# A recurrence of 64 steps: bias additions, transposes and gate order rearranged, loop written out

## The chip, the cores and the metric

The kernel runs on one core of one Trainium2 chip. The metric is the device time of one execution in microseconds, the median of several. A core has five engines that run side by side and wait for each other by semaphores: TensorE (matmuls and transposes), VectorE, ScalarE, GpSimd and SyncE, which here issues most of the DMAs. Matmul results land in PSUM; everything else lives in SBUF, and GpSimd works here on SBUF alone.

## What is computed

A GRU runs over 64 time steps; its output is added to the input, and the sum goes through one transformer block whose normalizations and gates are conditioned on a vector. The change touches only the GRU part.

```python
def cell(h, x):                      # x: [64, 512] at one step, h: [64, 512]
    gi = x @ W_ih + b_ih             # [64, 1536]
    gh = h @ W_hh + b_hh
    i_r, i_z, i_n = jnp.split(gi, 3, axis=-1)
    h_r, h_z, h_n = jnp.split(gh, 3, axis=-1)
    r = jax.nn.sigmoid(i_r + h_r)
    z = jax.nn.sigmoid(i_z + h_z)
    n = jnp.tanh(i_n + r * h_n)
    h_new = (1.0 - z) * n + z * h
    return (h_new, h_new)
x = x + gru(cond, x)                 # 64 steps, batch 64, width 512
x = x + transformer_block(x, cond)   # adaptive layer norm, attention, feed-forward
```

All of it is in float32. The kernel gets float32 accuracy from matmuls on rounded operands: each operand is split into a high part (the rounded value) and a low part (the rest), and three products hi x hi, hi x lo, lo x hi are added.

## The kernel before

`recurrence` keeps all GRU weights in SBUF, as high and low halves (`wih_hi`, `wih_lo`, `whh_hi`, `whh_lo`). Steps go in pairs, p = 0 to 31, with d = 0 for the even and d = 1 for the odd step, s = 2p + d. The state h is 64 rows of 512; it is folded to 128 partitions of 256 columns, so that VectorE's elementwise work uses all partitions. `fold(c)` gives the partitions and columns of half c.

One step runs like this.

- TensorE multiplies the transposed state `hT` with the recurrent weights. `hT` holds, for each of four chunks k of 128, 64 columns of the high part and 64 of the low part, so one matmul gives hi and lo rows at once: rows 0 to 63 of the result belong to the high part, 64 to 127 to the low part. `project_h` (L445) does this for gates R and N (512 columns each, banks `ps_gate_r`, `ps_gate_n`) and for the first half of Z (256 columns, `ps_gate_z`); twelve shorter matmuls (L500) give the second half of Z in the bank `ps_hT`. Each result sets `s_gate`.
- VectorE adds the two row halves and the input part: `t_r` and `ar` for gate R, `t_n` and `hn` for N, `t_z` and two `az` for Z. ScalarE makes r, n and z of them (`r_t`, `n_t`, `z_t`). VectorE makes `m_t` = hn * r, `an` = m_t + gi_n, then `dd` = h - n, `e_t` = dd * z, h = e_t + n. The order of its instructions is written out: t_r, ar, t_n, hn, t_z, m_t, az (first half), an, az (second half), dd, e_t, h.
- When h is there, TensorE turns it: two transposes (`turn_h`, L426) into one bank, `ps_hT`. ScalarE copies all 256 columns to the high part (`take_hT`, L247), VectorE subtracts to get the low part (`take_hT_lo`, L321), and gate R of the next step starts when both are there.

The input part x W_ih is made one pair ahead (`project_x`, L436): 36 matmuls per pair for both steps together, spread over the time in which VectorE and ScalarE work on the state. 15 of them follow the Z matmuls in an even step and 3 its transposes of h; 15 and 3 in an odd step likewise. An even step begins with four transposes of the next pair's x (`turn_x`). ScalarE copies the results out of PSUM (`take_gi`, L253): gi_n and gi_z at the start of an even step, before its sigmoid of r, eight copies; gi_r in an odd step after the sigmoid of r, two copies. GpSimd then adds the biases in place (`add_bias`, L195), for both steps of the pair one after the other: gi_r in the odd step, gi_n and gi_z after the odd step's state. It also makes `xh` = x + h, which SyncE stores to DRAM.

The order on each engine is that of the program. There is a loop (`Fori`) over pairs 1 to 30 on each engine, with pairs 0 and 31 (on SyncE also 30) outside; semaphore values in it come from the loop register. The transformer behind it is written out without loops. It starts when the recurrence has stored all its rows.

## Time and profile before

| what | us |
|---|---|
| device time, median of 3 runs | 3258.19 (3254.68 to 3258.64) |
| profiled execution: device time | 3258.04 |
| profiled execution: span of the trace | 3256.3 |
| TensorE busy | 3108.6 (95%) |
| VectorE busy | 1575.9 (48%) |
| ScalarE busy | 1020.1 (31%) |
| GpSimd busy | 509.3 (16%) |
| mean granted clock of TensorE | 0.987 of full speed |

The device time has 1.74 us around the span of the trace. Busy shares are means over stages with different limits; a gain has to be read in the stage where it falls. Matmuls are pipelined: one of 512 columns is shown 0.39 us long, but the next starts 0.23 us after it. So their starts, not their lengths, tell how fast TensorE goes.

### The profile page before, as it was taken

The numbers are of one execution on the slowest core, as the hardware profiler recorded it, in microseconds if no ns is written. First come the engines' busy times: TensorE is split into PE (matmuls) and PEld (weight loads), VectorE is DVE, ScalarE is ACT, GpSimd is POOL, SyncE is SP. The second block draws the span as 40 slices with busy tenths as digits, with TensorE's granted clock in tenths as the row PEclk, the third lists the DMA queues.
The fourth block names the chain that finished last, engine by engine and source line by source line (L and its number), as shares of the span: only waits on it lengthen the run. The fifth ranks groups of instructions, "written<-read, shape, count | busy, mean of one in ns | idle before, by whom it ended". The sixth has DMA issues, their size and how long they took to land.

```text
span 3256.3 us, 45391 instructions
## 1 busy us (share of the span) xinstructions
PE 3108.6 (95%) x17680; PEld 2567.3 (79%) x17680; DVE 1575.9 (48%) x2496; ACT 1020.1 (31%) x1715; POOL 509.3 (16%) x665
## 2 busy tenths in 40 slices
PE   6999999996999999999999999999999999999999
PEld 5777777875788877878888788788887878888787
DVE  4666666664433345353333634433345353333632
ACT  3333333332322223332222333322223332222332
POOL 1323333231000022040000401200022040000402
PEclk9999999998999999999999999999999999999999
DMA  6111111112211122231110322311122231111321
GB/s 198 35 35 32 35 34 37 35 32 63 84 30 49 46 65 88 78 113 53 56 43 30 108 81 61 117 33 47 45 65 88 78 114 53 54 43 34 100 78 59
DMA packets 155531, 205.99 MB, mean 63 GB/s; under 512 B 24944, under 2 KB 90992, under 8 KB 155376
## 3 DMA queue, kind: packets, MB, share of 16 engines
q1 hardware_dynamic: 142752, 202.04, 20.4%
q10 hardware_dynamic: 12624, 1.75, 0.4%
q8 instruction: 114, 1.87, 0.2%
q14 instruction: 41, 0.34, 0.0%
HBM read 178.30 MB, written 25.43 MB: 63 GB/s over the span
## 4 chain that ended last, share of the span: by engine, by line
issue 65%; POOL 6%; DMA 2%; PE 2%; SPq 0%; POOLq 0%; ACT 0%; DVE 0%; DVEq 0%
PE ps_u L1211 2%; POOL y L1001 2%; DMA gt<-gate_dram 1%; POOL y L975 1%; POOL rstd L989 1%; POOL y L1004 1%; DMA res_dram<-xr 1%; POOL y L978 1%; POOL shift_by L992 0%; POOL veps L985 0%; POOL xr L995 0%; POOL less_mean L986 0%; DMA kT<-gate_dram 0%; SPq L891 0%; DMA xr<-res_dram 0%
## 5 line engine op out<-in xcount | busy, mean ns | idle before, releaser
L1211 PE MATMUL ps_u<-xnT_hi,wq_hi 128*128 128x512 f32 x1024 | 410.8, 401 | 17.6 <-DVE xnT_lo L1200 17.6
L1211 PE MATMUL ps_u<-xnT_hi,wq_lo 128*128 128x512 f32 x1024 | 401.9, 393 | 0.0
L1211 PE MATMUL ps_u<-xnT_lo,wq_hi 128*128 128x512 f32 x1024 | 401.2, 392 | 0.0
L1067 ACT CAST at_hi<-ps_pv 128x512 fp32r<-128x512 f32 x128 | 68.5, 587 | 604.6 <-PE ps_pv L1296 604.6
L1211 PE MATMUL ps_u<-wo_hi,at_hi 128*128 128x512 f32 x640 | 251.3, 393 | 6.3 <-DVE at_lo L1131 6.2
L975 POOL TENSOR_TENSOR y<-y,gt 128x512 f32<-128x512 f32 x24 | 32.6, 1360 | 1420.6 <-DVE y L1150 1395.9
L1105 DVE TENSOR_TENSOR v<-ps_u,bv 128x512 f32<-128x512 f32 x128 | 88.4, 690 | 333.5 <-PE ps_u L1211 333.5
L1211 PE MATMUL ps_u<-wo_hi,at_lo 128*128 128x512 f32 x640 | 249.3, 389 | 0.0
L1211 PE MATMUL ps_u<-wo_lo,at_hi 128*128 128x512 f32 x640 | 249.1, 389 | 0.0
L1211 PEld LDWEIGHTS ps_u<-xnT_hi,wq_hi 128*128 128x128 f32 x1024 | 193.9, 189 | 61.3 <-issue 14.2
L1211 PEld LDWEIGHTS ps_u<-xnT_hi,wq_lo 128*128 128x128 f32 x1024 | 193.7, 189 | 42.2
L1211 PEld LDWEIGHTS ps_u<-xnT_lo,wq_hi 128*128 128x128 f32 x1024 | 194.4, 190 | 38.6
L1150 DVE TENSOR_TENSOR y<-ps_u,y 128x512 f32<-128x512 f32 x192 | 131.9, 687 | 190.4 <-PE ps_u L1211 190.0
L1046 ACT ACTIVATE v<-ps_u,f1b 128x512 f32<-128x512 f32 x128 | 88.3, 689 | 378.3 <-PE ps_u L1211 378.3
L1211 PE MATMUL ps_u<-xnT_hi,wk_hi 128*128 128x512 f32 x512 | 205.9, 402 | 0.0
L1211 PE MATMUL ps_u<-wv_hi,xnT_hi 128*128 128x512 f32 x512 | 202.8, 396 | 0.0
L1211 PE MATMUL ps_u<-xnT_hi,wk_lo 128*128 128x512 f32 x512 | 200.5, 392 | 0.0
L1211 PE MATMUL ps_u<-wv_hi,xnT_lo 128*128 128x512 f32 x512 | 199.8, 390 | 0.0
L1211 PE MATMUL ps_u<-wv_lo,xnT_hi 128*128 128x512 f32 x512 | 199.7, 390 | 0.0
L1211 PE MATMUL ps_u<-xnT_lo,wk_hi 128*128 128x512 f32 x512 | 199.4, 389 | 0.0
L1031 ACT ACTIVATE kT<-ps_u,qkvb 128x512 f32<-128x512 f32 x128 | 88.2, 689 | 186.9 <-PE ps_u L1211 186.9
L1031 ACT ACTIVATE qT<-ps_u,qkvb 128x512 f32<-128x512 f32 x128 | 88.2, 689 | 186.1 <-PE ps_u L1211 184.1
(169 smaller groups left out, 6653.0 us busy)
## 6 DMA issues: line engine op xcount, KB each, us to landing
raw<-in_L_cond_qkv_w_dram SPq DMA_DIRECT2D x96, 512.0 KB, 3.6
raw<-in_L_cond_ffn_w_dram SPq DMA_DIRECT2D x64, 512.0 KB, 3.6
xr<-res_dram SPq DMA_DIRECT2D x64, 256.0 KB, 2.9
raw<-in_L_cond_out_w_dram SPq DMA_DIRECT2D x32, 512.0 KB, 3.7
x_res<-in_x_dram SPq DMA_DIRECT2D x128, 64.0 KB, 2.2
res_dram<-xh SPq DMA_DIRECT2D x128, 64.0 KB, 2.0
gt<-gate_dram SPq DMA_DIRECT2D x64, 128.0 KB, 3.1
res_dram<-xr SPq DMA_DIRECT2D x32, 256.0 KB, 2.1
```

Of the source, the lines that this page charges most:

```text
L975: nc.gpsimd.tensor_tensor(y[:, t, :], y[:, t, :], gt[n2 % 2][:], ALU.mult).then_inc(s_gated, 1)
L978: nc.gpsimd.tensor_tensor(y[:, t, :], y[:, t, :], xr[n % 2][:], ALU.add).then_inc(s_x2, 1)
L989: nc.gpsimd.tensor_tensor(rstd[b][:], veps[:], mhalf[:], ALU.pow).then_inc(s_rstd, 1)
L1001: nc.gpsimd.tensor_tensor(y[:, t, :], y[:, t, :], kT[1][:, t % FIN, :], ALU.mult).then_inc(s_end_gated, 1)
L1004: nc.gpsimd.tensor_tensor(y[:, t, :], y[:, t, :], qT[1][:, t % FIN, :], ALU.add).then_inc(s_end, 1)
L1031: nc.scalar.activation((qT, kT)[w][hf][:, hd, :], bank(st)[:], ACT.Identity, bias=qkvb[:, w * H + q * HQ + hd:w * H + q * HQ + hd + 1]).th ...
L1046: nc.scalar.activation(v_sb[n % 2][:], bank(st)[:], ACT.Gelu, bias=bias)
L1067: nc.scalar.copy(to[:, :, s, :], ps_pv[s][:].rearrange("p (x t) -> p x t", t=T)).then_inc(s_at_hi, 1)
L1105: nc.vector.tensor_tensor(v_sb[t % 2][:], bank(st)[:], bv[:], ALU.add).then_inc(s_dve_took, 1)
L1150: done_y = nc.vector.tensor_tensor(y[:, t, :], bank(st)[:], bias[:] if first else y[:, t, :], ALU.add)
L1211: last = nc.tensor.matmul(bank(st)[:], a(ha, k), w(hw, k), start=(k == 0 and i == 0), stop=(k == KC - 1 and i == 2))
```

## The change

The recurrence is rewritten. What differs in the work:

- GpSimd adds the biases of one step at a time, right behind xh of the step before. `gi_r` has two buffers per step of the pair (by the parity of p), so that ScalarE can copy it before the sigmoid of r in the odd step.
- VectorE's order: m_t and an come before t_z and the two az, which set `s_az` once.
- `turn_h` writes the two halves of h's transpose to two banks (the second one to the first columns of `ps_gate_z`) and signals each; the copy and the subtraction are done half by half; `project_h` takes the chunks in the order 0, 2, 1, 3, and in gate R waits for the halves one by one.
- The semaphores `s_gi_raw` and `s_gi` are split by gate; VectorE waits for the biases in every step. TensorE waits for the copy of each gate before it overwrites its bank.
- Before step 0 ScalarE copies out only gate R; N and Z come in step 0, behind the transfers of the `ada` biases.
- The loops over pairs are written out as 64 steps on each engine.

The diff, cut:

```diff
-        bias_r, bias_r_hh = sb("bias_r", [P, D]), sb("bias_r_hh", [P, D])
...
-        gi_r = [sb(f"gi_r{d}", [P, D]) for d in range(2)]
+        gi_r = [[sb(f"gi_r{i}{d}", [P, D]) for d in range(2)] for i in range(2)]
...
-        ps_hT_v = ps_hT[:, 0:HD].rearrange("p (i c b) -> p i c b", i=2, c=2)
+        ps_hT = [t[:, 0:P].rearrange("p (c b) -> p c b", c=2) for t in (ps_hT0, ps_gate[Z])]
...
-        ps_z = [ps_gate[Z][:, 0:HD], ps_hT[:, HD:D]]
+        ps_z = [ps_gate[Z][:, 0:HD], ps_hT0[:, HD:D]]
...
+            def add_bias(g, s):
+
+                p, d = s // 2, s % 2
+                pool.wait_ge(s_gi_raw[g], p + 1)
+                if g == R:
+                    gi, bias = gi_r[p % 2][d][B:2 * B, :], bias_r[B:2 * B, :]
+                else:
+                    gi, bias = (gi_n[d][:], bias_n[:]) if g == N else (gi_z[d][:], bias_z[:])
+                nc.gpsimd.tensor_tensor(gi, gi, bias, ALU.add).then_inc(s_gi[g], 1)
...
+            add_bias(R, 0)
+
+
+            for s in range(T):
+                pool.wait_ge(s_gi[R], s + 1)
+                if s:
+                    pool.wait_ge(s_gi[Z], s)
+                    add_res(s - 1)
+                    pool.wait_ge(s_xh, s)
+                if s % 2 == 0:
+                    add_bias(R, s + 1)
+                    pool.wait_ge(s_gi[R], s + 2)
+                add_bias(N, s)
+                pool.wait_ge(s_gi[N], s + 1)
+                add_bias(Z, s)
+                if s % 2 == 1 and s + 1 < T:
+                    pool.wait_ge(s_gi[Z], s + 1)
+                    add_bias(R, s + 1)
...
-            def take_hT():
-                nc.scalar.copy(hT_v[:, :, :, 0:B], ps_hT_v).then_inc(s_hT_hi, 1)
+            def take_hT(n):
+                for i in range(2):
+                    act.wait_ge(s_htr, 2 * n + i + 1)
+                    nc.scalar.copy(hT_v[:, i, :, 0:B], ps_hT[i]).then_inc(s_hT_hi, 1)
...
-            for g in (R, N, Z):
-                act.wait_ge(s_gi_mm, g + 1)
-                take_gi(g)
+            take_gi(R, 0)
...
+            for s in range(T):
+                p, d = s // 2, s % 2
+                if d == 0:
+                    if p + 1 < PAIRS:
                         act.wait_ge(s_xtr, p + 2)
...
                         take_xT()
...
+                    take_gi(N, p)
+                    take_gi(Z, p)
+                elif p + 1 < PAIRS:
+                    take_gi(R, p + 1)
+                act.wait_ge(s_ar, s + 1)
+                nc.scalar.activation(r_t[:], ar[:], ACT.Sigmoid).then_inc(s_r, 1)
+                act.wait_ge(s_an, s + 1)
+                nc.scalar.activation(n_t[:], an[:], ACT.Tanh).then_inc(s_n, 1)
+                act.wait_ge(s_az, s + 1)
+                nc.scalar.activation(z_t[:], az[:], ACT.Sigmoid).then_inc(s_z, 1)
+                if s + 1 < T:
+                    take_hT(s + 1)
...
+            def take_hT_lo(n):
+                for i in range(2):
+                    dve.wait_ge(s_hT_hi, 2 * n + i + 1)
...
+                dve.wait_ge(s_r, s + 1)
+                dve.wait_ge(s_hn, s + 1)
+                nc.vector.tensor_tensor(m_t[:], hn[:], r_t[:], ALU.mult).then_inc(s_m, 1)
+                dve.wait_ge(s_gi[N], s + 1)
+                dve.wait_ge(s_m, s + 1)
+                nc.vector.tensor_tensor(an[:], m_t[:], gi_n[d][:], ALU.add).then_inc(s_an, 1)
+
+                dve.wait_ge(s_gate, 4 * s + 3)
+                dve.wait_ge(s_gi[Z], s + 1)
+                nc.vector.tensor_tensor(t_z[:], ps_z[0][B:2 * B, :], gi_z[d][B:2 * B, :], ALU.add)\
+                    .then_inc(s_tz, 1)
+                dve.wait_ge(s_tz, s + 1)
+                nc.vector.tensor_tensor(az[0:B, :], ps_z[0][0:B, :], t_z[:], ALU.add)
+                dve.wait_ge(s_gate, 4 * s + 4)
+                nc.vector.tensor_tensor(az[B:2 * B, :], ps_z[1][0:B, :], gi_z[d][0:B, :], ALU.add).then_inc(s_az, 1)
...
             def turn_h(d):
-                for i in range(2):
-                    last = nc.tensor.transpose(ps_hT[:, i * P:(i + 1) * P], h[d][:, i * P:(i + 1) * P], ident[:])
-                last.then_inc(s_htr, 1)
+                for i, to in enumerate((ps_hT0, ps_gate[Z])):
+                    nc.tensor.transpose(to[:, 0:P], h[d][:, i * P:(i + 1) * P], ident[:]).then_inc(s_htr, 1)
...
+            def project_h(g, s):
+                to, n_cols = (ps_z[0], HD) if g == Z else (ps_gate[g][:], D)
+                for k in (0, 2, 1, 3):
+                    if g == R and k < 2:
+                        pe.wait_ge(s_hT_hi, 2 * s + k + 1)
+                        pe.wait_ge(s_hT_lo, 2 * s + k + 1)
...
-            body(0)
-            with pe.Fori(1, PAIRS - 1) as p:
-                body(p)
-            body(PAIRS - 1, last=True)
```

`add_res(s)` is the old xh addition of step s in a function of its own. `project_z` holds the twelve short matmuls of Z's second half. The matmuls of the input projection stand where they stood.

## Rows read from the trace of the kernel before

**Rows 1.** Busy time by stretches: us, PE, PEld, DVE, ACT, POOL, clock, DMA share.
```profile
46.63:757.00 710.37, 675.91 (x3623) 562.55 (x3623) 484.84 (x974) 244.21 (x592) 219.05 (x249) 1.00 0.14 37
...
830.00:3256.00 2426.00, 2371.45 (x13762) 1957.71 (x13760) 1045.54 (x1458) 741.55 (x1079) 275.58 (x376) 0.99 0.22 66
```

**Rows 2.** Who waits on TensorE, 40 to 760 us: total, times, longest.
```profile
PE ps_hT L428 <- DVE h L409: 24.4, 32, 1.6
PE ps_gate_r L449 <- DVE hT L322: 10.1, 32, 0.3
PE ps_gi_r L440 <- ACT xT_hi L251: 6.0, 1, 6.0
```

**Rows 3.** Timeline of TensorE, steps 616 to 635 us: start, length, operation.
```profile
620.79 0.39 PE L440 MATMUL ps_gi_n<-wih_hi,xT_lo 128*128 128x512 f32 x1
621.03 0.38 PE L428 MATMUL ps_hT<-ident,h 128*128 128x128 f32 x2
...
621.71 0.40 PE L440 MATMUL ps_gi_n<-wih_hi,xT_lo 128*128 128x512 f32 x1
622.42 0.47 PE L449 MATMUL ps_gate_r<-whh_hi,hT 128*128 128x512 f32 x1 [0.32 <-DVE hT L322]
...
628.36 0.28 PE L500 MATMUL ps_hT<-whh_hi,hT 128*64 128x256 f32 x1
...
631.67 0.39 PE L440 MATMUL ps_gi_z<-wih_hi,xT_lo 128*128 128x512 f32 x1
632.80 0.44 PE L428 MATMUL ps_hT<-ident,h 128*128 128x128 f32 x2 [0.73 <-DVE h L409]
...
633.54 0.39 PE L440 MATMUL ps_gi_z<-wih_hi,xT_lo 128*128 128x512 f32 x1
633.77 0.60 PE L433 MATMUL ps_xT<-ident,x_pair 128*128 128x128 f32 x4
634.25 0.47 PE L449 MATMUL ps_gate_r<-whh_hi,hT 128*128 128x512 f32 x1
```

**Rows 4.** Timeline of VectorE in the same two steps.
```profile
616.20 0.85 DVE L381 TENSOR_TENSOR hn<-ps_gate_n,t_n 64x256 f32<-64x256 f32 x2
...
617.54 0.43 DVE L391 TENSOR_TENSOR m_t<-hn,r_t 128x256 f32<-128x256 f32 x1
...
620.30 0.43 DVE L409 TENSOR_TENSOR h<-e_t,n_t 128x256 f32<-128x256 f32 x1
...
627.08 0.85 DVE L381 TENSOR_TENSOR hn<-ps_gate_n,t_n 64x256 f32<-64x256 f32 x2
627.96 0.43 DVE L387 TENSOR_TENSOR t_z<-ps_gate_z,gi_z 64x256 f32<-64x256 f32 x1
628.42 1.00 DVE L391 TENSOR_TENSOR m_t<-hn,r_t 128x256 f32<-128x256 f32 x1
...
629.79 1.06 DVE L395 TENSOR_TENSOR an<-m_t,gi_n 128x256 f32<-128x256 f32 x1
...
632.32 0.42 DVE L409 TENSOR_TENSOR h<-e_t,n_t 128x256 f32<-128x256 f32 x1
```

**Rows 5.** Timeline of GpSimd in the same two steps.
```profile
615.45 1.44 POOL L203 TENSOR_TENSOR gi_z<-gi_z,bias_z 128x256 f32<-128x256 f32 x2 [0.16 <-ACT gi_z L262]
...
627.84 2.72 POOL L203 TENSOR_TENSOR gi_r<-gi_r,bias_r 64x512 f32<-64x512 f32 x2 [6.14 <-ACT gi_r L258]
```

**Rows 6.** Timeline of ScalarE and VectorE behind the transposes of h.
```profile
621.44 0.37 ACT L248 CAST hT<-ps_hT 128x256 fp32r<-128x256 f32 x1 [1.80 <-PE ps_hT L428]
...
621.85 0.42 DVE L322 TENSOR_TENSOR hT<-ps_hT,hT 128x256 fp32r<-128x256 f32 x1 [1.12 <-ACT hT L248]
```

**Rows 7.** Groups by shape, 60 to 757 us: total busy us, mean ns of one.
```profile
L258 ACT COPY gi_r<-ps_gi_r 64x512 f32<-64x512 f32 x61 | 35.5, 581 | 1.1
...
L367 DVE TENSOR_TENSOR t_r<-ps_gate_r,gi_r 64x512 f32<-64x512 f32 x61 | 42.3, 693 | 90.0 <-PE ps_gate_r L449 90.0
```

**Rows 8.** Timeline of ScalarE's queue before step 0.
```profile
39.20 5.92 ACTq L284 DMA_DIRECT2D adab_gate<-in_L_cond_ada_b_dram  x2
```

325 lines of the change are left out of this document (122 added, 203 removed).

## The prediction, made before the changed kernel had run

> **What bounds the kernel now.** I read the busy time by stretches first. The recurrence takes 710.4 us from the first projection of the loop to the last pair of steps, and in it TensorE is busy 675.9 us, 95%, at a granted clock of 1.00; the transformer behind it takes the other 2426 us, is not touched by the change, and has TensorE busy 98% at 0.99 [rows 1]. So TensorE sets the pace in both, and of the 710 us only what TensorE does not fill can be won. The second view is who TensorE waits for in the recurrence: three entries, 24.4 us for the new state h (32 times), 10.1 us for the transposed state hT (32 times), 6.0 us once for xT_hi at the start [rows 2]. Thirty-two is one per pair of steps, so the two steps of a pair differ, and the third view must be the timeline of one pair, engine by engine.
>
> On TensorE, an even step ends with a projection matmul at 620.79 and the transposes of h at 621.03: 0.24 us, near its ordinary pitch (633.54 to 633.77 is 0.23), no wait. An odd step ends with the matmul at 631.67 and the transposes at 632.80, where 631.90 was the free slot: 0.90 us lost [rows 3]. (The wait view says 0.73 because it counts from the modelled end of a 0.39 us matmul, not from its pitch of 0.23.) After the transposes three matmuls of the input projection run. Out of an even step gate R then starts at 622.42, where 621.71 + 0.23 = 621.94 was free: 0.48 lost. Out of an odd step four transposes of x stand in between (633.77, 0.60 long) and gate R starts at 634.25, with no wait marked [rows 3].
>
> Why the odd step is late stands on VectorE. From the end of hn to the end of h the even step takes 617.05 to 620.73, 3.68 us, the odd one 627.93 to 632.74, 4.81 us [rows 4]. m_t takes 0.43 in the even step and 1.00 in the odd one, and an takes 1.06. In that time GpSimd runs its two bias additions on gi_r (627.84 to 630.56); in the even step the last of its additions, on gi_z, run from 615.45 to 616.89 and are over before m_t at 617.54 [rows 4, 5]. t_z, which reads PSUM and one SBUF tile, runs under the same gi_r additions in 0.43, undisturbed; only the operations with both inputs in SBUF are held [rows 4, 5].
>
> **The change, part by part.** The sum is made against the profiled execution: span 3256.3, device time 3258.04, which is 0.15 under the median of three, 3258.19.
>
> (1) Bias additions behind the new state. GpSimd now does xh right when h is there, then the biases: in an odd step gi_n and gi_z (one half each), then gi_r of the next step; in an even step gi_r for the odd step, then gi_n and gi_z as soon as ScalarE has copied them out. The same eight operations per pair. In the odd step xh, gi_n and gi_z need about 3 x 0.72 = 2.2 us from h on (0.72 is half of the 1.44 for two [rows 5]; xh has the same shape), so GpSimd is free at 620.73 + 2.2 = 622.9. ScalarE takes the copies of gi_r now before the sigmoid of r and directly behind hT, possible because gi_r has a second buffer: hT is out at about 622.0, two copies of 0.58 [rows 6, 7] end at 623.2, and one addition of 2.72 / 2 = 1.36 at 624.6, almost four microseconds before m_t (628.42). In the even step ScalarE's order is unchanged, gi_n and gi_z come when they came, with half the work. So m_t of the odd step falls to its even 0.43, an falls likewise, and h ends 3.68 after hn: at 627.93 + 3.68 = 631.61 in place of 632.74. The slot is 631.90, the latency from h to the transposes 0.06 (632.74 to 632.80), so the wait is gone with 0.23 in hand. What is late next is TensorE itself. Gain: 31 odd steps (all but the last pair's, which has no projections), 31 x 0.90 = 27.9 us. At the low end, if only the marked 0.73 comes back, 22.6. The wait of step 0, the 1.6 in rows 2, has another cause and stays.
>
> (2) m_t and an now stand ahead of t_z and both az. The same operations stand between hn and dd, so the sum stays, tanh starts earlier, the sigmoid of z and dd start when they did. Queued behind an on VectorE are t_z, az, az, then dd; their gate results are old by then (the last z matmul starts at 628.36 [rows 3] and is needed by the second az, at about 629.7). VectorE waits for s_gi of N and Z in each step; GpSimd gave both long before. I put zero here. Cover: the 0.23 us in hand. Beyond it every 0.1 us costs 0.1 on each of 62 steps, 6.2 us.
>
> (3) Transposing in halves. Today hT costs transposes, one ScalarE copy (621.44, 0.37), one VectorE subtraction (621.85, 0.42), then 0.15 to gate R: 1.39 us from 621.03 [rows 3, 6]. Half widths: ScalarE's copies of 256 and 512 columns take 0.37 and 0.581, 0.21 per 256 columns, so 128 columns fewer save 0.11; VectorE's t_r with 512 columns takes 0.693 and t_z with 256 takes 0.43, so 128 fewer save 0.13 [rows 4, 6, 7]. The first half also need not wait for the second transpose: four transposes take 0.60, two 0.38, so one costs 0.11 [rows 3]. First half ready: 1.39 - 0.11 - 0.13 - 0.11 = 1.04 after the transposes' start, 622.07 for 622.42. Gate R begins with chunks 0 and 2, four matmuls, 0.9 us; the second half is ready about 0.3 us behind the first and is covered. Gain 0.35 us where nothing else is in between: the starts of 31 odd steps, of step 62 (no x transposes in the last pair) and of step 63: 33 x 0.35 = 11.6 us. Bounds: 0.07 if a half costs nearly what a whole does (2.3 us), 0.48 if the wait goes altogether (15.8 us); I take the middle one because it goes by widths that these engines show. Out of an odd step the x transposes fill the time: 633.77 plus four of about 0.11 is 634.21 against 634.25, so 0 to 0.04, at most 1.2 us; I take 0. The second semaphore wait inside gate R is satisfied when TensorE reaches it: nothing.
>
> (4) Unrolling. Same instructions, constants for register values. TensorE's back edge lies between the matmul at 633.54 and the x transposes at 633.77: 0.23, the ordinary pitch, so the loop costs TensorE nothing today [rows 3]. Straight-line code runs at the same density through all of the transformer at 98% busy [rows 1], so I put zero. The Trainium skill, "Runtime: NRT & Kernel Launch", Instruction fetch mechanics, says that a taken branch out of the fetched window stalls the engine and favours full unrolling; by that alone unrolling would bring a gain of its own. The trace does not bear it out at this back edge, so it stands below as a rival with little chance.
>
> (5) Start. In step 0 TensorE waits 6.0 us for xT_hi [rows 2], which ScalarE writes only after issuing eight small transfers, the last two of which took 5.92 us from 39.20 [rows 8]. The change issues them after two copies (R) instead of ten (R, N, Z); the eight others, of 256 columns, were 8 x 0.37 = 3.0 us. xT_hi may come 0 to 3.0 us earlier; but those copies now stand before the sigmoid of r in step 0, and r was waited for by nobody before, so part is given back. I take 1.5 us, between 0 and 3.
>
> (6) The end of the recurrence, its stores and the transformer: unchanged, only earlier. Zero.
>
> Sum: 27.9 + 11.6 + 1.5 = 41.0 us; 3258.0 - 41.0 = **3217.0 us**, 1.3% faster. Smallest gain: 22.6 + 2.3 + 0 = 24.9, 3233; largest: 27.9 + 15.8 + 1.2 + 3.0 = 47.9, 3210. TensorE's clock: denser work at 98% already runs at 0.99 in the transformer, so I expect no lower level.
>
> **The rivals.** A: *the wait for h stays.* The new order or a bias addition that still overlaps makes the chain as long in both steps as it was in the odd one. Then only (3) and (5) remain: 3258.0 - 13.1 = 3244.9. For it: the chain has only 0.23 us in hand. Against it: the even step of today shows the undisturbed chain fitting under the same TensorE work. Chance 0.10.
>
> B, *slower: the collision moves to hT.* Today GpSimd is idle or just done with xh when hT_lo is written (621.85); tomorrow its additions run exactly there. If they hold these subtractions, each transposed state is late by up to one addition, 0.72 in the odd steps and 1.36 in the even ones, 1.04 on average, on the very path that feeds gate R: 62 x 1.04 = 64.5 us, 3217 + 64.5 = 3281.5. It decides from 41/62 = 0.66 us per step. Against it: hT_lo reads PSUM and one SBUF tile, and t_z of that kind took 0.43 at 627.96 under the gi_r addition [rows 4, 5]. Chance 0.05. The Trainium skill, "SBUF — State Buffer", Who interferes with whom, says that a VectorE instruction with one SBUF input never contends with GpSimd and one with two does against its reads; the trace agrees in both halves (0.43, and 0.43 against 1.00).
>
> C: *nothing that can be measured.* The unrolled code or its fetches take back what is won: 41 us over the 3623 matmuls of the recurrence's stretch [rows 1] is 11 ns each, on a pitch of 230; 3252 to 3264. Nothing in the transformer's rows speaks for it. Chance 0.03, and 0.01 for more than that, slower.
>
> D: *a back edge stall is hidden today*, and unrolling brings more than counted: with the 0.04 us that remain unexplained before gate R, 31 x 0.04 = 1.2 us, and the start in full, another 1.5: 3214. Chance 0.01.
>
> **How the numbers follow.** Forecast case 0.80, A 0.10, B 0.05, C 0.03 and 0.01, D 0.01. The bounds of the forecast case are 3210 to 3233; the runs shown spread over 4 us (3254.68 to 3258.64), so I add 2 to 3 on each side: 3208 to 3236. That leaves out A, B, C: 0.19. Faster by over 0.2%, which is about what a measurement of this kernel can tell from no change (6.5 us, below 3251.7): forecast, A and D, 0.91. Within: 0.03. Slower: 0.06.
>
> **What would show it.** In the profile after: m_t and an at 0.43 and 0.41 in all 64 steps, no operation of GpSimd under them; the wait of TensorE for h gone but for step 0; a wait for hT of 0.1 to 0.2 marked in every odd step and none in the even; an odd step, from transposes of h to transposes of h, 11.77 - 0.35 - 0.90 = 10.5 us long in place of 11.77 (621.03 to 632.80). ScalarE's and VectorE's half operations near 0.26 and 0.29. If the odd step stays above 11 us, (1) is wrong; if gate R starts more than 1.2 us after the transposes of h, (3) is. If hT_lo shows durations above 0.5, B has come.

## The result, and the profile after

| what | before | after |
|---|---|---|
| device time, median of 4 runs each, side by side | 3256.89 us (3254.68 to 3258.64) | 3204.52 us (3198.95 to 3206.56) |
| profiled execution: device time | 3258.04 | 3204.95 |
| span of its trace | 3256.3 | 3202.3 |
| mean granted clock | 0.987 | 0.988 |

The ratio is 0.9834, 95% interval 0.9821 to 0.9848: 1.7% faster, 52 us by the medians, 54.0 by the spans. The forecast was 3217.0, 41 us faster, with 3208 as its low end. The direction was right; the gain is a third larger than forecast, and the time lies outside the range.

Three marks in the trace tell where the 54.0 us came from: the transposes of h at the start of step 0, the first weight matmul of the transformer, and the end.

| stretch | before | after | difference |
|---|---|---|---|
| to step 0's transposes of h | 53.39 | 44.44 | -8.95 |
| from there to the first weight matmul (818.26 and 765.09) | 764.87 | 720.65 | -44.22 |
| from there to the end | 2438.04 | 2437.21 | -0.83 |

The middle row is called the loop stretch below. It is used for the experiments too, because it leaves out what the start and most of the transformer do. From one execution to another it is far steadier than the whole time: two pairs of kernels with the same loop agree in it within 0.2 us (764.87 and 764.92, 720.65 and 720.82), while the last stretch lies between 2434.3 and 2439.2 in the twelve traces in which its code is the same. So the 0.83 of the last row says nothing.

The view of who waits on TensorE, after, 40 to 720 us (total, times, longest), has one line, the hT of the last step. It stands against the three lines, 40.5 us in all, of [rows 2] (read from 40 to 760 us, since that recurrence is longer).

```profile
PE ps_gate_r L409 <- DVE hT L294: 0.7, 1, 0.7
```

The timeline of TensorE over one pair, after (start, length, operation), answers to [rows 3]. Odd step: 513.00 to 523.55. The even step before it: 502.25 to 513.00.

```profile
502.25 0.27 PE L387 MATMUL ps_hT<-ident,h 128*128 128x128 f32 x1
502.38 0.48 PE L397 MATMUL ps_gi_z<-wih_hi,xT_hi 128*128 128x512 f32 x1
...
503.16 0.60 PE L391 MATMUL ps_xT<-ident,x_pair 128*128 128x128 f32 x4
503.51 0.47 PE L409 MATMUL ps_gate_r<-whh_hi,hT 128*128 128x512 f32 x1
...
512.77 0.39 PE L397 MATMUL ps_gi_n<-wih_hi,xT_lo 128*128 128x512 f32 x1
513.00 0.27 PE L387 MATMUL ps_hT<-ident,h 128*128 128x128 f32 x1
...
514.04 0.47 PE L409 MATMUL ps_gate_r<-whh_hi,hT 128*128 128x512 f32 x1
...
523.55 0.27 PE L387 MATMUL ps_hT<-ident,h 128*128 128x128 f32 x1
```

The transposes of h now come one ordinary pitch (0.23) behind the projection matmul ahead of them, in both steps (512.77 to 513.00; 523.32 to 523.55). The odd step takes 10.55 us, the even one 10.75. Out of the even step, gate R starts 1.04 us after the transposes (513.00 to 514.04) for 1.39 before; out of the odd one, 1.26 (502.25 to 503.51) for 1.45 before [rows 3].

VectorE, after, in the same odd step, and GpSimd beside it, answer to [rows 4, 5]:

```profile
508.18 0.85 DVE L347 TENSOR_TENSOR hn<-ps_gate_n,t_n 64x256 f32<-64x256 f32 x2
509.13 0.43 DVE L352 TENSOR_TENSOR m_t<-hn,r_t 128x256 f32<-128x256 f32 x1
509.66 0.42 DVE L355 TENSOR_TENSOR an<-m_t,gi_n 128x256 f32<-128x256 f32 x1
...
512.44 0.42 DVE L373 TENSOR_TENSOR h<-e_t,n_t 128x256 f32<-128x256 f32 x1
513.61 0.29 DVE L294 TENSOR_TENSOR hT<-ps_hT,hT 128x128 fp32r<-128x128 f32 x1 [0.74 <-ACT hT L233]
...
519.67 0.43 DVE L352 TENSOR_TENSOR m_t<-hn,r_t 128x256 f32<-128x256 f32 x1
520.20 0.43 DVE L355 TENSOR_TENSOR an<-m_t,gi_n 128x256 f32<-128x256 f32 x1
```

```profile
513.09 0.74 POOL L194 TENSOR_TENSOR xh<-x_res,h 128x256 f32<-128x256 f32 x1 [4.90 <-issue]
...
514.71 0.74 POOL L187 TENSOR_TENSOR gi_z<-gi_z,bias_z 128x256 f32<-128x256 f32 x1
515.53 1.29 POOL L187 TENSOR_TENSOR gi_r<-gi_r,bias_r 64x512 f32<-64x512 f32 x1
```

m_t and an take 0.43 and 0.42 to 0.43 in both steps. GpSimd is done at 516.82, 2.85 us before the odd step's m_t. hT's low half (513.61) runs while GpSimd works on xh (513.09 to 513.83), and takes 0.29 as a half of 0.42 should. From the end of hn to the end of h it is 509.03 to 512.86 = 3.83 us, and 519.57 to 523.41 = 3.84; 4.81 in the odd step before.

The start is the part that the forecast had small. ScalarE before step 0, first in the kernel before (rows that were not shown ahead), then after (ACTq is ScalarE's queue of transfers, of which the length is the time to issue them):

```profile
31.30 1.50 ACT L262 COPY gi_n<-ps_gi_n 64x256 f32<-64x256 f32 x4
32.45 0.47 ACTq L281 DMA_DIRECT2D adab_col<-in_L_cond_ada_b_dram  x1
...
34.60 4.56 ACTq L281 DMA_DIRECT2D adab_col<-in_L_cond_ada_b_dram  x3
...
45.22 0.59 ACT L251 CAST xT_hi<-ps_xT 128x512 fp32r<-128x512 f32 x1 [10.89 <-issue]
```

```profile
28.66 1.51 ACTq L264 DMA_DIRECT2D adab_col<-in_L_cond_ada_b_dram  x3
...
31.87 1.18 ACTq L267 DMA_DIRECT2D adab_gate<-in_L_cond_ada_b_dram  x2
33.31 0.59 ACT L236 CAST xT_hi<-ps_xT 128x512 fp32r<-128x512 f32 x1 [2.00 <-PE ps_xT L391]
```

SyncE's six large loads of `ada_w`, in the kernel after:

```profile
32.07 8.75 SPq L151 DMA_DIRECT2D raw<-in_L_cond_ada_w_dram  x6
```

Before, the eight small transfers were issued from 32.45 to 45.12, together with and behind the six loads of SyncE, which began at 32.03 there too. After, they are issued from 28.66 to 33.05, nearly all of them ahead of the loads. ScalarE spends 4.4 us on them in place of 12.7, and xT_hi is at 33.31 in place of 45.22. That the loads are what holds the small transfers up is read from this order; no run held the loads back instead.

TensorE's 6.0 us of waiting for xT_hi had a price behind it as well. In the kernel before, the matmuls behind the wait start 0.43 us apart, in place of 0.23:

```profile
46.63 0.77 PE L440 MATMUL ps_gi_r<-wih_hi,xT_hi 128*128 128x512 f32 x1 [5.98 <-ACT xT_hi L251]
47.20 0.63 PE L440 MATMUL ps_gi_r<-wih_lo,xT_hi 128*128 128x512 f32 x1
```

The granted clock is 0.50 of full speed from 46.63 to 49.76, 1.2 GHz; for the same matmuls after, from 41.00 to 44.40, it is 1.00, 2.4 GHz. The fifteen matmuls ahead of step 0's transposes take 4.8 us before (46.63 to 51.42, start to start) and 3.2 after (41.01 to 44.21), 1.6 less.

### The profile page after: what moved, and what is told of

It is laid out like the page before. It is cut to its first block, busy times and chain, and to the rows that moved or that the text cites. A ratio compares the mean times of both kernels' runs of the same rounds, so it can differ in the third digit from the quotient of the medians.

```text
span 3202.3 us, 43965 instructions
## 1 busy us (share of the span) xinstructions
PE 3097.4 (97%) x17680; PEld 2564.3 (80%) x17680; DVE 1547.0 (48%) x2560; ACT 1021.5 (32%) x1780; POOL 508.1 (16%) x665
## 4 chain that ended last, share of the span: by engine, by line
issue 65%; POOL 6%; PE 3%; DMA 2%; SPq 0%; DVE 0%; ACT 0%; POOLq 0%; DVEq 0%
PE ps_u L1164 3%; POOL y L954 2%; DMA gt<-gate_dram 2%; POOL y L928 1%; POOL rstd L942 1%; POOL y L957 1%; DMA res_dram<-xr 1%; POOL y L931 1%; POOL shift_by L945 0%; POOL veps L938 0%; POOL xr L948 0%; SPq L844 0%; POOL less_mean L939 0%; DMA xr<-res_dram 0%; DMA kT<-gate_dram 0%
```

## The experiments

Each kernel was timed beside the kernel before on the same chip, in three rounds; the median of before was 3257.4 to 3260.4 there. "After" in a comparison of medians is the 3204.52 above, which was measured against a before of 3256.89; so differences of medians can be off by some 3 us, as these medians of before differ, and the sizes of the parts are taken from the loop stretch.

### The start alone, in the kernel before (b_start)

```diff
-            for g in (R, N, Z):
-                act.wait_ge(s_gi_mm, g + 1)
-                take_gi(g)
+            act.wait_ge(s_gi_mm, 1)
+            take_gi(R)
...
+            for g in (N, Z):
+                act.wait_ge(s_gi_mm, g + 1)
+                take_gi(g)
```

> The kernel before with one edit: ScalarE issues the eight small transfers of the ada biases behind the two copies of gi_r, ahead of the eight copies of gi_n and gi_z. Theory 1 (the surplus over the forecast lies at the start: in the kernel before these transfers queue behind SyncE's six large loads of ada_w and hold ScalarE until 45.1 us, so xT_hi is late): xT_hi starts at 34 to 37 us in place of 45.2, the transposes of step 0's state come at 44 to 46 in place of 53.4, and the kernel is 7 to 9 us faster than before, 3248 to 3250. Rival (the start is worth what the forecast gave it, 1.5 us, and the surplus comes from writing the loops out): 0 to 3 us, 3254 to 3257.

Measured: 3249.93 us for 3258.49 of before, ratio 0.9972 (0.996 to 0.9983). The transfers are issued from 30.26 to 34.66, and xT_hi comes at 37.76, because here eight copies still stand ahead of it; step 0's transposes come at 46.51, 6.9 us earlier. ScalarE in this kernel:

```profile
30.26 1.52 ACTq L280 DMA_DIRECT2D adab_col<-in_L_cond_ada_b_dram  x3
...
34.71 1.50 ACT L262 COPY gi_n<-ps_gi_n 64x256 f32<-64x256 f32 x4 [1.79 <-issue]
```

A gain of 8.6 us by the medians, with nothing of the recurrence's steps changed (loop stretch 764.92 for 764.87); SyncE's loads begin at 33.67 here. The time at the start is that of the transfers' place against SyncE's loads.

### The start undone, in the kernel after (a_late)

```diff
-            take_gi(R, 0)
+            for g in (R, N, Z):
+                take_gi(g, 0)
...
-                    take_gi(N, p)
-                    take_gi(Z, p)
+                    if p:
+                        take_gi(N, p)
+                        take_gi(Z, p)
```

> The kernel after with the start as it was before: ScalarE copies gi_r, gi_n and gi_z out and only then issues the ada bias transfers. Theory 1 (the order of these transfers against SyncE's ada_w loads is what gained at the start): step 0's transposes of h at 52 to 54 us in place of 44.4, 7 to 9 us slower than after, 3212 to 3215. Rival (it needs the other changes too, or something else in the start gained): within 3 us of after.

Measured: 3214.07, ratio 0.986 (0.9844 to 0.9877), 9.5 us above after. Step 0's transposes are at 53.78 again, the wait for xT_hi is back with 5.3 us, and the loop stretch is that of after (720.82 for 720.65). The experiments agree from both sides. Undoing the start costs 9.3 us up to step 0's transposes (53.78 less 44.44); doing it alone gains 6.9 there, because the eight copies (3.0 us) still stand ahead of xT_hi. The start is worth about 9 us.

### The loops written out, in the kernel before (b_unroll)

```diff
-            with pe.Fori(1, PAIRS - 1) as p:
+            for p in range(1, PAIRS - 1):
```

(The same on all five engines.)

> The kernel before with one edit: the loops over pairs are written out on all five engines, nothing else. Theory 1 (loops cost TensorE nothing): within 2 us of before, a pair of steps still 22.66 us. Rival (each pass of the loop costs a stall, and the surplus over the forecast comes from there): 7 to 12 us faster, a pair 0.2 to 0.4 us shorter.

Measured: 3259.68, ratio 1.0004 (0.9995 to 1.0014). TensorE's wait for h, 40 to 760 us, stands as in [rows 2] (24.4 there), and the other two within 0.8 us of theirs:

```profile
PE ps_hT L428 <- DVE h L409: 25.7, 32, 1.1
```

Unrolling gives nothing. By the medians it costs nothing either, but the trace shows a small cost. The steps repeat within some 0.03 us, so their lengths, from transposes of h to transposes of h, can be compared: 11.84 us for 11.77 in the odd ones, 10.95 for 10.93 in the even ones, and one odd step of 12.13. From step 0's transposes to the last Z matmul that is 721.33 us for 718.48, 2.9 more (the loop stretch: 1.9 more); a_all below, also written out, has 720.94. What costs this time is open. Rivals C and D fall with it.

### VectorE's order undone, in the kernel after (a_order)

```diff
+                nc.vector.tensor_tensor(t_z[:], ps_z[0][B:2 * B, :], gi_z[d][B:2 * B, :], ALU.add)
                 nc.vector.tensor_tensor(m_t[:], hn[:], r_t[:], ALU.mult).then_inc(s_m, 1)
+                nc.vector.tensor_tensor(az[0:B, :], ps_z[0][0:B, :], t_z[:], ALU.add)
                 dve.wait_ge(s_gi[N], s + 1)
...
-                nc.vector.tensor_tensor(t_z[:], ps_z[0][B:2 * B, :], gi_z[d][B:2 * B, :], ALU.add)
-                nc.vector.tensor_tensor(az[0:B, :], ps_z[0][0:B, :], t_z[:], ALU.add)
```

> The kernel after with VectorE's old order: t_z, m_t, az, an, az. Theory 1 (with GpSimd out of the way the order is worth nothing, since the same operations stand between hn and dd): within 3 us of after, and no wait for h; hn's end to h's end 3.7 us in place of 3.83, as m_t no longer stands directly behind hn. Rival (the new order is what brings h in time): the wait for h comes back, 10 us or more.

Measured: 3202.07, ratio 0.9829 (0.9813 to 0.9846): within the error of after, if anything faster; its loop stretch is 1.1 shorter (719.52). VectorE in this kernel:

```profile
508.52 0.85 DVE L347 TENSOR_TENSOR hn<-ps_gate_n,t_n 64x256 f32<-64x256 f32 x2
509.40 0.43 DVE L352 TENSOR_TENSOR t_z<-ps_gate_z,gi_z 64x256 f32<-64x256 f32 x1
...
510.32 0.42 DVE L358 TENSOR_TENSOR az<-ps_gate_z,t_z 64x256 f32<-64x256 f32 x1
510.66 0.41 DVE L361 TENSOR_TENSOR an<-m_t,gi_n 128x256 f32<-128x256 f32 x1
...
512.54 0.43 DVE L373 TENSOR_TENSOR h<-e_t,n_t 128x256 f32<-128x256 f32 x1
```

In the old order t_z and m_t begin 0.03 us behind the operation ahead of them, and `an` begins 0.08 ahead of the end of the first az (510.66 for 510.74); in the new one m_t stands directly behind hn, whose result it reads, and begins 0.10 behind it (509.03 to 509.13), and an again 0.10 behind m_t (509.56 to 509.66). From the end of hn to the end of h it is 509.37 to 512.97 = 3.60 us here, 3.83 after. The new order lengthens the chain by 0.23 us, two times 0.07 for these gaps and the rest for the overlap that is gone, and brings nothing; it costs nothing only because TensorE is still later. How near that is can be read from the free slot: of before, transposes at 631.90 less the latency of 0.06, less the end of hn at 627.93, allow 3.91 us [rows 3, 4]. The old order leaves 0.31 of it, the new one 0.08.

### hT in one piece, in the kernel after (a_whole)

```diff
             def take_hT(n):
-                for i in range(2):
-                    act.wait_ge(s_htr, 2 * n + i + 1)
-                    nc.scalar.copy(hT_v[:, i, :, 0:B], ps_hT[i]).then_inc(s_hT_hi, 1)
+                act.wait_ge(s_htr, n + 1)
+                nc.scalar.copy(hT_v[:, :, :, 0:B], ps_hT_v).then_inc(s_hT_hi, 1)
```

(And likewise the subtraction, the two transposes, which share a bank again, and gate R's wait.)

> The kernel after with the transposed state in one piece again: both transposes into one bank, one copy, one subtraction, one wait ahead of gate R. Theory 1 (the halves shorten the way from h to gate R by 0.35 us, in even steps too, where the x transposes in between end earlier than I had counted): gate R 1.39 us behind the transposes out of an even step (1.04 in after) and 1.4 out of an odd one (1.26): 33 x 0.35 + 31 x 0.15 = 16 us slower than after, about 3221. The forecast's own term, odd starts alone: 11.6, about 3216. Rival (half operations bring nothing, since fixed costs double): within 4 us of after.

Measured: 3218.89, ratio 0.9872 (0.9855 to 0.9888), 14.4 us above after; the loop stretch is 14.6 longer. TensorE in this kernel; the first two rows are the start of gate R out of an even step, the other three out of an odd one:

```profile
502.75 0.39 PE L384 MATMUL ps_hT<-ident,h 128*128 128x128 f32 x2
504.15 0.47 PE L407 MATMUL ps_gate_r<-whh_hi,hT 128*128 128x512 f32 x1 [0.31 <-DVE hT L291]
...
513.65 0.38 PE L384 MATMUL ps_hT<-ident,h 128*128 128x128 f32 x2
514.56 0.60 PE L389 MATMUL ps_xT<-ident,x_pair 128*128 128x128 f32 x4
515.04 0.47 PE L407 MATMUL ps_gate_r<-whh_hi,hT 128*128 128x512 f32 x1
```

Out of the even step 1.40 us in place of 1.04, the 0.35 of the forecast. Out of the odd step 1.39 in place of 1.26: here lies what the forecast left out. From the x transposes to gate R it is 0.48 us in this kernel (514.56 to 515.04) and in before (633.77 to 634.25), but 0.35 after (503.16 to 503.51). So four x transposes occupy TensorE for 0.35 us only, and the other 0.13 was a wait for hT that no view marked.

### Both bias additions in the odd step, from the end of t_n on (a_bias, a_bias_order)

GpSimd does both additions on gi_r in the odd step, as before the change, but at a time that t_n sets; the copies stay early. a_bias has VectorE's new order, a_bias_order the old one.

```diff
-                if s % 2 == 0:
-                    add_bias(R, s + 1)
-                    pool.wait_ge(s_gi[R], s + 2)
...
                 if s % 2 == 1 and s + 1 < T:
                     pool.wait_ge(s_gi[Z], s + 1)
+                    pool.wait_ge(s_tn, s + 1)
                     add_bias(R, s + 1)
+                    pool.wait_ge(s_gi[R], s + 2)
+                    add_bias(R, s + 2)
```

> The kernel after with GpSimd's two additions on gi_r moved back: both in the odd step, from the end of t_n on, so that they run under m_t and an. Theory 1 (VectorE operations with both inputs in SBUF wait for GpSimd's addition that runs): m_t near 1.0 and an above 1.0 us in odd steps, 0.43 in even ones; with the new order nothing stands between them, so h is 1.6 to 1.9 us late, of which 0.1 is covered: 31 x 1.5 to 1.8 = 46 to 56 us slower than after, about 3255. If the two operations suffer only as in the kernel before (1.2 us together): 31 x 1.1 = 34 us, about 3239. Rival (GpSimd isn't the cause, the order is): no more than 5 us slower than after.

> Both undone in the kernel after: GpSimd's additions on gi_r back under the odd step's m_t and an, and VectorE's old order. Theory 1: with t_z and az between them the two held operations lose 1.1 to 1.2 us together, as in the kernel before, of which 0.3 is covered, since the old order brings h 0.23 us earlier than the new one: 31 x 0.8 to 0.9, 25 to 28 us slower than a_order, 3227 to 3231, and 9 to 13 us faster than a_bias. Rival (the two changes don't act on each other): a_bias less what a_order gained, 3236 to 3240.

Measured, a_bias: 3240.35, ratio 0.9946 (0.9929 to 0.9962), 35.8 us above after (loop stretch: 36.0), so it was the smaller of the two losses that the theory left open. a_bias_order: 3214.02, ratio 0.9857 (0.9841 to 0.9873), 12.0 above a_order (loop stretch: 12.1); the expected loss, more than twice that, did not come. Both kernels begin the two additions 0.10 us behind the start of hn (527.79 and 522.40), and yet they cost a third as much with the old order. VectorE and GpSimd in a_bias_order:

```profile
529.03 0.43 DVE L358 TENSOR_TENSOR m_t<-hn,r_t 128x256 f32<-128x256 f32 x1
...
529.83 1.06 DVE L363 TENSOR_TENSOR an<-m_t,gi_n 128x256 f32<-128x256 f32 x1
...
527.79 2.81 POOL L187 TENSOR_TENSOR gi_r<-gi_r,bias_r 64x512 f32<-64x512 f32 x2 [3.60 <-DVE t_n L344]
```

The same in a_bias:

```profile
523.25 0.73 DVE L354 TENSOR_TENSOR m_t<-hn,r_t 128x256 f32<-128x256 f32 x1
524.09 1.33 DVE L357 TENSOR_TENSOR an<-m_t,gi_n 128x256 f32<-128x256 f32 x1
...
522.40 2.73 POOL L187 TENSOR_TENSOR gi_r<-gi_r,bias_r 64x512 f32<-64x512 f32 x2 [3.36 <-DVE t_n L344]
```

The first of two additions takes 1.29 to 1.30 us in each of these kernels, the second 1.35 to 1.44. In a_bias_order m_t begins at 529.03, 0.06 before the first addition ends (529.09), and takes its ordinary 0.43; only an is held, until 530.89, 0.29 behind the end of the second addition (530.60). In a_bias m_t begins 0.39 us sooner after hn, with 0.45 of the first addition to go (it ends at 523.70), and ends at 523.98, 0.28 behind it; an meets most of the second addition and ends 0.29 behind its end. With one held operation TensorE's slot is missed by 0.32 us (532.29 + 0.23 to the transposes at 532.84), with two 0.97 is marked as wait (30.0 us in 31 steps). So the cost of the collision is no fixed sum for two additions; it depends on which VectorE operations they meet. Neither kernel is the change's part 1 undone, since in before the additions began later against hn (0.09 before its end [rows 4, 5], here 0.75); the next two come nearer.

### Part 1 undone: additions at their old time (a_undo1), and a little later (a_hn)

a_undo1 has VectorE's old order, both additions in the odd step with no wait on t_n, and ScalarE's copies of gi_r behind the sigmoid of r again:

```diff
-                elif p + 1 < PAIRS:
-                    take_gi(R, p + 1)
                 act.wait_ge(s_ar, s + 1)
                 nc.scalar.activation(r_t[:], ar[:], ACT.Sigmoid).then_inc(s_r, 1)
+                if d == 1 and p + 1 < PAIRS:
+                    take_gi(R, p + 1)
```

a_hn is a_bias_order with `pool.wait_ge(s_hn, s + 1)` in place of the wait on t_n.

> The kernel after with part 1 undone in full: VectorE's old order, ScalarE's copies of gi_r behind the sigmoid of r again, and both additions on gi_r right behind them. Unlike in a_bias_order, where the additions started 0.75 us before hn's end and held an alone (1.06 us, m_t 0.42), GpSimd starts again 0.1 us before hn's end. Theory (a held operation ends 0.2 to 0.3 us after the addition that runs): m_t 1.0, an 1.06, hn's end to h's end 4.8 us in odd steps, TensorE waits about 0.8 us longer there than in a_order: 31 x 0.8 to 0.9, 25 to 28 us slower than a_order, 3227 to 3230. Rival (the wait has another cause, and additions under m_t and an cost what a_bias_order showed): 12 us, 3214.

> As a_bias_order, but GpSimd's two additions start at the end of hn, 0.04 us behind it. Theory (held until 0.2 to 0.3 us after the end of the addition): the first ends 1.4 and the second 2.76 us after hn's end, so m_t takes about 1.15 us and an ends 3.05 us after hn's end in place of 1.70; hn's end to h's end 4.95 us, of which 0.3 is covered: 31 x 1.05 = 32 us slower than a_order, about 3234. Rival (cost depends on how many additions overlap, not on when they end): as a_undo1.

Measured, a_undo1: 3236.12, ratio 0.9933 (0.9915 to 0.9951), 34.1 above a_order; its loop stretch is 32.6 longer (752.11 for 719.52). a_hn: 3239.81, ratio 0.9941 (0.9923 to 0.9958), 3.7 more. VectorE, GpSimd and TensorE's waits in a_undo1:

```profile
521.02 1.05 DVE L357 TENSOR_TENSOR m_t<-hn,r_t 128x256 f32<-128x256 f32 x1
...
522.44 1.07 DVE L362 TENSOR_TENSOR an<-m_t,gi_n 128x256 f32<-128x256 f32 x1
...
520.50 2.73 POOL L187 TENSOR_TENSOR gi_r<-gi_r,bias_r 64x512 f32<-64x512 f32 x2 [4.34 <-ACT gi_r L244]
...
PE ps_hT L388 <- DVE h L374: 24.7, 31, 0.8
```

That is the picture of before [rows 2, 4, 5]: m_t 1.05, an 1.07, a chain of 4.86 us from the end of hn (520.54 to 525.40), 24.7 us of wait in 31 odd steps. m_t ends 0.28 behind the first addition (522.07 for 521.79) and an 0.28 behind the second (523.51 for 523.23). TensorE's free slot was at 524.28 + 0.23 = 524.51, the transposes come at 525.46: 0.95 lost in each odd step. To that comes a pitch: behind transposes that had to wait, the next matmul follows after 0.20 (525.46 to 525.66) and not 0.13 (502.25 to 502.38, after), 0.07 more. (0.95 + 0.07) x 31 = 31.6, and 32.6 were measured. This is part 1 of the forecast, and it is 4 to 5 us more than the 27.9 there. It is also more than the 25 to 28 us expected of this run: the operations took what was expected, and the loss of TensorE's slot was put 0.1 us too small in each odd step.

In a_hn the additions start at 524.00, 0.14 behind hn's end. VectorE there:

```profile
524.35 1.22 DVE L358 TENSOR_TENSOR m_t<-hn,r_t 128x256 f32<-128x256 f32 x1
```

It ends at 525.57, 0.28 behind the end of the first addition (525.29), and from hn's end to h's end it is 523.86 to 528.89 = 5.03 us. That is 1.12 beyond the 3.91 that the slot allows; with the 0.07 of pitch, 31 x 1.19 = 36.9, and the loop stretch is 37.0 longer than that of a_order (756.52), where 32 were expected. So a_hn loses 4.4 us more than a_undo1 by the loop stretch, with the same two additions and the same order on VectorE; their ratios alone do not tell them apart.

### All parts undone, the loops still written out (a_all)

> The kernel after with parts 1, 2, 3 and the start undone, so that only the loops stay written out, and the semaphores split. Theory (these parts are the whole of the change): the time of before, 3255 to 3262, an odd step of 11.8 us and an even one of 10.9. Rival (something else in the rewrite gained too): 5 us or more faster than before.

Measured: 3257.99 for 3257.41 of before, ratio 1.0001 (0.9992 to 1.0011). TensorE's waits in this kernel, against [rows 2]:

```profile
PE ps_hT L387 <- DVE h L373: 25.3, 32, 1.1
PE ps_gate_r L410 <- DVE hT L294: 10.1, 32, 0.3
PE ps_gi_r L398 <- ACT xT_hi L236: 6.4, 1, 6.4
```

The second buffer of gi_r and gate R's chunk order stay in this kernel, beside the written-out loops and the split semaphores. So nothing else in the change moves the time by more than the 2 to 3 us that the loops cost in the trace. The parts close in the loop stretch, too: a_all 766.54 less after 720.65 is 45.9; additions 32.6, less 1.1 for the order (720.65 - 719.52), and halves 14.6 make 46.1.

### What the waits point to next (best, best2)

With TensorE almost without a wait in the recurrence, the next loss on its way is behind it. After, TensorE waits 22.4 us in two waits for the first normalized rows of the transformer. ScalarE issues a load of column biases there that takes 10.2 us, and then waits for the row biases that SyncE loads (`ob` and `b2`, the latter shown as b), which it doesn't read:

```profile
734.72 10.20 ACTq L962 DMA_DIRECT2D f1b<-in_L_cond_ffn_b_dram  x1
...
748.70 1.52 ACT L1027 ACTIVATE xn<-xr,shift_by,rstd 128x512 f32<-128x512 f32 x2 [27.10 <-DMA b<-in_L_cond_ffn_b_dram]
```

best is a_order with the two column loads issued by SyncE inside the recurrence:

```diff
+                if s in (9, 13):
+                    to, src = columns[s == 13]
+                    sp.dma_start(to[:], ...).then_inc(s_columns, 16)
...
-            act.dma_start(qkvb[:], ...)
-            act.dma_start(f1b[:], ...)
-            act.wait_ge(s_const, 64)
```

best2 also moves SyncE's two loads of row biases (`ob`, `b2`) behind the first eight normalizations.

> The kernel after with VectorE's old order, and with the same lesson applied where the transformer starts: the column-wise loads of qkv_b and ffn_b1, which ScalarE issued there (10.2 us of issue, with its first normalization 9 us late), are issued by SyncE in steps 9 and 13 of the recurrence, and ScalarE doesn't wait for the two row biases, which it doesn't read. Theory: the first xn starts at 7 to 8 us behind the first load of xr in place of 14.5, so 6 to 10 us faster than a_order: 3192 to 3197. Rival (the first weight chunks or their splitting on ScalarE are what ends last there, or SyncE's issue delays the recurrence): within 2 us of a_order.

> As best, and SyncE issues the two row biases of the transformer (256 KB each) behind the loads of the first eight normalizations in place of ahead of the third: in best the third load of xr took 10.2 us to issue behind them. Theory (the queue is backed up by the row biases): the third xn starts 4 to 8 us earlier, the first weight matmul too, 3190 to 3194. Rival (the first weight chunks back it up): within 2 us of best, 3198.

Measured, best: 3197.78, ratio 0.9809 (0.9793 to 0.9826); the first xn is at 738.35 in place of 748.70, the first weight matmul at 758.54, 6.2 us before that of a_order (764.73). The median is 4.3 us below a_order's, short of the 6 to 10 expected. Only part of the ten microseconds arrives, because the third xn is late now, at 748.23. It needs the first of these loads of rows:

```profile
739.19 10.20 SPq L864 DMA_DIRECT2D xr<-res_dram  x3
```

The expectation of best2 read this row as an issue of 10.2 us, and that is wrong. It stands for three loads, at 739.19, 740.55 and 749.07, each of which takes 0.32 to 0.33 us to issue; the last one waits 8.2 us for its buffer, until the third xn has read it. What is slow is the landing: VectorE has the rows of the first of them at 745.68, 6.5 us after its issue, where the two loads ahead of the weights landed after 2.7 to 3.0.

best2: 3194.92, ratio 0.9808 (0.979 to 0.9825); first weight matmul at 757.20. That is a miss. Without the two row loads ahead of it, the same load of rows, issued at 738.95, still lands after 5.4 us (with its followers it is this row):

```profile
738.95 9.09 SPq L864 DMA_DIRECT2D xr<-res_dram  x3
```

The third xn comes 1.3 us earlier (746.89 for 748.23), not the four or more that were expected. What slows the landing was not settled; the first weight loads, which stand ahead of it in both kernels, are the nearest candidate. Against after, the first weight matmul comes 6.5 us earlier in best and 7.9 in best2 (765.09 less 758.54 and 757.20), and the medians are 6.7 and 9.6 lower; the interval of best2's ratio just reaches that of after, so the traces carry this more than the ratios. best and best2 are not told apart by their ratios.

## Why the prediction was right or wrong

**The two-step pattern and its cause: right.** That the odd step alone waits for h, that GpSimd's additions on gi_r cause it, and that m_t and an return to 0.43 once they are moved: [rows 4, 5] against the rows of after, and a_undo1 brings all of it back. An odd step of 10.55 us was measured where 10.5 was forecast; under **The sum** stands why that is in part luck.

**Term (1), 27.9: right in kind, 4 to 5 us too small.** It counted the slot lost in one pair of the trace, 0.90. It left out that the matmul behind transposes which waited comes later as well (in before at 632.99, 0.19 behind them, for 0.13 after: 0.06), and part 1 undone in the changed kernel loses 0.95, not 0.90. a_undo1 gives 31.6 from its rows, 32.6 in the loop stretch.

**Term (2), order of VectorE, zero: a cost of 1.1 us by the loop stretch, with a wrong cover.** "The same operations stand between hn and dd, so the sum stays" is the step that failed. The chain became 0.23 us longer, by two gaps of 0.10 in place of 0.03 and by the overlap of an with the first az, which the new order has not. The forecast had 0.23 in hand and took it for untouched; measured are 0.31 with the old order and 0.08 with the new. So anything beyond 0.08 us more on VectorE's chain would have brought the price that the forecast named beyond the cover, 6.2 us for each 0.1.

**Term (3), the halves: 0.35 right, the zero for the starts out of odd steps wrong.** Gate R at 1.04 behind the transposes, forecast 1.04. The step that failed is "the x transposes fill the time: 633.77 plus four of about 0.11 is 634.21". The 0.11 came from the difference of two shown lengths (0.60 and 0.38), and lengths of matmuls are modelled. The starts say 0.35 for four, so hT was late in before out of the odd step too, by 634.25 - 634.12 = 0.13. 33 x 0.35 = 11.6 becomes, with 0.13 x 31 = 4.0, 15.6; a_whole measured 14.4 and 14.6. The forecast's bound of 1.2 us for this was a bound worked out of the same wrong length, and so no bound.

**Term (4), unrolling, zero: right by the medians** of b_unroll, with a cost of 2 to 3 us in its trace. The Trainium skill, "Runtime: NRT & Kernel Launch", Instruction fetch mechanics, favours unrolling because a taken branch can stall an engine's fetch; with loop bodies of one pair, 22.7 us, on five engines, b_unroll shows no such gain (1.0004, 0.9995 to 1.0014), and its steps are 0.02 to 0.07 us longer.

**Term (5), the start, 1.5 (0 to 3): wrong, 9.** The step that failed is the bound: "the eight others were 8 x 0.37 = 3.0 us", taken as all that the move can be worth. It treated the transfers as work with a duration of its own that starts earlier. Yet [rows 8] showed two small transfers that took 5.92 us to issue, and after, the same two took 1.18. The time was that of their place beside and behind SyncE's loads. Moving the transfers by 3.8 us (32.45 to 28.66) put them ahead of the loads that begin at 32.03, and 8.3 of the 12.7 us went. In the trace of before TensorE waited 6.0 us for xT_hi and 1.6 for step 0's h [rows 2], and the forecast said that the second has another cause and stays. It had the same cause: step 0's sigmoid of r stands behind xT_hi on ScalarE. After, both are gone, and with them the 1.6 that the slow matmuls behind the first wait took more. Counted from starts and pitches the two waits are 6.1 and 1.7, so 9.5 with the slow matmuls; TensorE comes to this place 0.5 us later in the trace of after (last Z matmul at 40.90 for 40.38), which leaves the 8.95. The trace of before had the row, and the question "what do they wait for" was not put to it. The Trainium skill, "DMA: Bandwidth & Descriptors", Issuing engines are not separate DMA queues, says that transfers of all engines run on the same DMA engines, and that starting them from several saves only issue time, usually small. The rows fit the first half: ScalarE's small transfers are slow to issue only beside SyncE's loads. The second does not hold here: the issue of eight transfers took 12.7 us of ScalarE, and f1b, 8 KB, took 10.20 us to issue and had landed 12.5 us after its issue began.

**Term (6), the rest: zero forecast, 0.8 measured,** which is not told from zero: the same code takes 2434.3 to 2439.2 us in twelve traces.

**The sum.** By the loop stretches of the experiments it is 32.6 for the additions, 14.6 for the halves, -1.1 for the order and -1.7 for the written-out loops (a_all 766.54 less before 764.87), 44.4 in all; with 8.95 for the start and 0.8 for the transformer 54.2, against the spans' 54.0. The forecast had 27.9 + 11.6 + 0 + 0 + 1.5 = 41.0. Of the 13 us that it missed, 7.5 are the start, 3.0 the halves, 4.7 the additions, and 0.8 the transformer, less 2.8 for the order and the loops. Two terms passed the bounds that made the low end: the start by 6.0 us (8.95 for 3.0) and the additions by 4.7 (32.6 for 27.9, the slot of one pair, with no room above it). Either bound put right would have moved the low end from 3208 to 3202 or 3203, below what was measured.

Read by steps, the loop's share of the miss lies in the even ones. A step is taken here from the transposes of h of the step before it, so what happens behind an odd step's transposes counts to an even one:

| step, transposes to transposes | before | after | forecast |
|---|---|---|---|
| odd | 11.77 | 10.54 | 10.5 |
| even | 10.93 | 10.76 | unchanged |

The odd steps gained 1.23 us where 0.90 + 0.35 = 1.25 was forecast, but by other terms: 0.97 for the additions (11.49 in a_undo1 for 10.52 in a_order), 0.34 for the halves (10.88 in a_whole), and 0.06 and 0.02 lost by the written-out loops and the order. That they cancel was luck. The even steps, put at nothing, gained 0.17 each, 5 us in all: 0.12 by the halves (10.88 in a_whole) and 0.08 by the additions (10.84 in a_undo1 for 10.76 in a_order), less 0.02 for the loops.

**The rivals.** A would have left a wait for h: none stands in the trace. B, the collision moving to hT: hT's low half ran under xh at 0.29, and beside the gi_r addition (503.15 to 504.44, hT at 503.06 to 503.34) at 0.28; not held, as forecast from t_z. C and D: b_unroll. Of the signs that were named ahead, one did not come: a wait for hT of 0.1 to 0.2 marked in the odd steps. It is there in the starts (gate R at 514.04, free at 513.68 + 0.23 = 513.91, so 0.13), but the view does not mark it, since the matmul ahead is shown until 514.08.

## What to carry to other kernels

When transfers are moved, ask first what they queue behind: two small ones that take microseconds to issue are waiting, and the gain of moving them is the wait, not the length of what they pass. A long wait of TensorE costs more than itself: here 6.0 us without a matmul were followed by 1.6 us lost at the lower clock. Read TensorE's idle time from starts and pitches in a stretch where nothing waits, never from shown lengths, in which a wait of 0.1 us disappears; thirty of those were 4 us here. And an operation of GpSimd beside VectorE costs what it does at the place where it stands: the same two additions cost 12 us or 33, by 0.7 us of place (a_bias_order, 0.75 before the end of hn, and a_undo1, 0.04).

## What was not expected of the hardware

- A VectorE operation with both inputs in SBUF that meets a GpSimd addition ends 0.28 to 0.29 us behind the end of that addition, however early it began: an at 530.89 for 530.60 in a_bias_order, 525.42 for 525.13 in a_bias, 523.51 for 523.23 in a_undo1; m_t at 523.98 for 523.70 in a_bias, 522.07 for 521.79 in a_undo1, 525.57 for 525.29 in a_hn. One that begins 0.06 before an addition ends loses nothing (m_t at 529.03), and neither does one under which the next addition begins. The Trainium skill, "SBUF — State Buffer", Who interferes with whom, says that a VectorE instruction with two inputs in SBUF contends with a GpSimd instruction that reads SBUF, and that one with at most one, outside the 2-port modes, does not; these rows agree with it.
- Eight small transfers from ScalarE took 12.7 us to issue beside and behind six large loads, and 4.4 us ahead of them; one column load of 8 KB took 10.20 us to issue at the start of the transformer.
- A VectorE operation that reads the result of the one directly ahead began 0.10 us behind it where its wait for that result is the last of two waits (m_t, an and e_t in after: 509.03 to 509.13, 509.56 to 509.66, 511.87 to 511.98), and 0.03 to 0.04 where it is the only wait or the first (az at 510.58 behind 510.55, h at 512.44 behind 512.40). Whether the waits are the reason was not tested.
- Transposes of h that had to wait are followed by the next matmul after 0.20 us (a_undo1), those that did not after 0.13.
- Writing out loops with bodies of 22.7 us on five engines gained nothing: the medians agree within 0.1%, and the trace is 2.9 us longer in the recurrence.
